# Weight pieces in the order of use at two stages' openings, a written-out end of the MLP, and a last turn's tail moved to DVE

## The chip, the cores and the metric

One core of one Trainium2 chip runs the whole program in one launch. The metric is the device time of an execution in microseconds; the time of a kernel is the median of its runs.

## The reference

Eight blocks of 512 rows by 512 columns pass through a decoder layer, all in float32:

```python
h = x + cosformer_attn(rmsnorm(x), qkv_w, qkv_b, out_w, out_b)     # causal, 16 heads of 32
m = gelu(rmsnorm(h) @ mlp_w1 + mlp_b1) @ mlp_w2 + mlp_b2           # 512 -> 2048 -> 512
x = layernorm(x + (h + m))
x = layernorm(x + cross_attn(ctx, x, mask))                        # 8 heads of 64, 1024 keys
xn = simple_rms_norm(x)
q = clip(round(xn * s), -128, 127) / s                             # s = 127 / max|xn| of the row
x = layernorm(x + q @ w_int8.T * weight_scale + bias)
```

## The kernel before

The program has four stages, one after the other, with all engines meeting between two stages: the attention (`attention_phase`), the MLP (`mlp_phase`), the projections for the cross attention (`projection_phase`) and the cross attention with the quantized product and the last norms (`cross_phase`). Each stage goes in turns over the eight blocks. In the attention, the projections and the cross stage the first and the last turn are written out and the others are a loop (`turn(0, first)`, a loop of `steady`, `turn(.., final)`); the MLP is one loop of eight turns.

The order of the work is written by hand for each engine. Engines meet through semaphores that count up: `wait_ge` waits for a count, `then_inc` raises it. DMAs are all issued from SyncE's queue (SP) in program order, so a load that waits for a semaphore holds back all loads behind it. Every product is made of three products of float32r halves: a value is rounded to a high half, and the difference from the value is its low half. So each weight passes through three steps before its first product: it is loaded into a staging slot, ScalarE rounds it into the high half (`w_rounded`), and DVE subtracts that from the staged value for the low half (`w_split`). The slot is free for the next load when DVE is done.

The attention's opening. X of block 0 is loaded, squared on ScalarE, scaled on DVE, turned by TensorE (L706) and evacuated into high and low halves (L491, L589). The weights come as ten pieces in two slots in the halves of `pT`: for each quarter of the rows of `qkv_w` a piece of 1024 columns (queries and keys) and one of 512 (values), then two pieces of `out_w`. ScalarE rounds them at L514, DVE takes the difference at L616. TensorE waits once for all ten (`pe.wait_ge(w_split, len(pieces))`), and then makes the values of four row tiles (L712 is the bias product that opens each), two chunks of keys and two of queries (L723 opens each).

The MLP's opening. H, the attention's result for block 0, is loaded first, then the two weight matrices in sixteen pieces of 512 KB in four slots; two slots lie in R, the tile of the residual, and two in HS, the tile of the scaled H. ScalarE (L955) and DVE (L977) take all sixteen pieces first. After them ScalarE squares H (L947), DVE forms the mean (L982), POOL its power of -1/2 (L915), and DVE scales H into HS (L985). TensorE turns it (L1028), ScalarE and DVE evacuate it (L951, L989), and the turns begin. A turn has sixteen column tiles g. `up(g)` makes twelve products into one of four banks, ScalarE applies the gelu (L965), DVE casts it to the high half (L1001), POOL makes the low half (L919), and `down(g)` adds twelve products to the four y banks, two steps behind `up`. During the loop POOL adds H and the bias to the residual R after g = 3 and 4, ScalarE squares the next block's H after g = 6, DVE scales it after g = 10, and TensorE turns it after `up(15)`. At the end of a turn DVE adds y to R, normalizes it (L124) with a power from POOL, and SP stores it. The eighth turn does the preparing steps too, for a block that isn't there (SP loads block 0 again).

The last turn of the cross stage has no heads left: only the tail of the last block's work stands in it, step after step. DVE adds y to the residual, measures and sums up; POOL takes the power (L117) and normalizes (x2, L124 through `ln_y["apply"]`); ScalarE squares (L1929); DVE and POOL form the rms; ScalarE scales and takes absolute values; DVE finds the step of quantization; POOL quantizes with two operations on each tile (L1879, L1883), each waiting for the one before; TensorE turns (L2116) and multiplies (L2127); DVE adds and measures; POOL normalizes (out, L124 again), and SP stores.

## Time and profile before

| what | us |
|---|---|
| median of 3 runs (lowest, highest) | 3413.93 (3410.53, 3416.77) |
| the profiled execution: device time | 3418.98 |
| its span, first to last instruction | 3417.1 |
| TensorE busy with products | 2942.9 (86%) |
| DVE busy | 1893.3 (55%) |
| ScalarE busy | 1640.9 (48%) |
| POOL busy | 1435.6 (42%) |

The mean granted clock of TensorE is 0.942 of full speed. All times in rows are microseconds from the first instruction of the span. PE is TensorE, ACT is ScalarE, DVE is VectorE, POOL is GpSimd, SPq is SyncE's queue. L12 is line 12 of the kernel's file; a name like `a_`, `m_`, `p_` or `c_` before a tile says which of the four stages it belongs to.

### The profile page before, as it was taken

How to read it: one execution, taken by the hardware profiler on the slowest of the kernel's cores; microseconds unless marked ns; L12 is line 12 of the kernel's file. 1: busy time of each engine (PE TensorE's matmuls, PEld its weight loads, DVE VectorE, ACT ScalarE, POOL GpSimd, SP SyncE). 2: the span in 40 equal slices, each digit the busy share in tenths (PEclk: the TensorE clock that was granted, in tenths of full speed). 3: DMA queues.
4: the chain of work that ended last, by engine and by line, in shares of the span. 5: the costliest groups of instructions: out<-in, count | busy, mean ns of one | idle time of the engine just before them, and what ended most of it. 6: DMA issues, size and time to landing. Idle time of an engine off the chain costs nothing. (4 is left out here: it accounts for less than half of the span.)

```text
span 3417.1 us, 45568 instructions
## 1 busy us (share of the span) xinstructions
PE 2942.9 (86%) x14128; PEld 2381.2 (70%) x14128; DVE 1893.3 (55%) x3147; ACT 1640.9 (48%) x2887; POOL 1435.6 (42%) x1104
## 2 busy tenths in 40 slices
PE   4888898887499999999499999939898898888883
PEld 3777777776388877888388888827676677677762
DVE  3665665665322112222356666538778778787782
ACT  2666666666311111111145455427656656666560
POOL 1676766677133333333134444310423433333334
PEclk9999999997699999999799999969999999999996
DMA  3343333333400111111237767665443444444441
GB/s 103 82 110 94 107 86 90 91 90 82 145 28 21 37 37 37 37 37 37 87 122 191 203 190 191 184 172 137 117 120 104 125 126 113 126 116 112 124 112 33
DMA packets 224671, 355.07 MB, mean 104 GB/s; under 512 B 27977, under 2 KB 96081, under 8 KB 224610
## 3 DMA queue, kind: packets, MB, share of 16 engines
q1 hardware_dynamic: 224610, 354.31, 36.7%
q8 instruction: 32, 0.52, 0.1%
q14 instruction: 29, 0.24, 0.0%
HBM read 194.82 MB, written 109.07 MB: 89 GB/s over the span
## 5 line engine op out<-in xcount | busy, mean ns | idle before, releaser
L461 POOL TENSOR_TENSOR a_pT_l<-a_pT,a_pT_h 128x512 fp32r<-128x512 f32 (+1 forms) x384 | 419.2, 1122 | 223.2 <-ACT a_pT_h L556 223.2
L1920 ACT ACTIVATE c_pT_h<-c_ps 128x512 fp32r<-128x512 f32 x512 | 304.0, 597 | 247.1 <-PE c_ps L2083 231.5
L1981 DVE TENSOR_TENSOR c_pT_l<-c_ps,c_pT_h 128x512 fp32r<-128x512 f32 x512 | 339.6, 682 | 78.5 <-ACT c_pT_h L1920 77.6
L965 ACT ACTIVATE m_g_f<-m_bank,m_b 128x512 f32<-128x512 f32 x128 | 88.0, 688 | 573.0 <-PE m_bank L134 573.0
L1001 DVE CAST m_g_h<-m_g_f 128x512 fp32r<-128x512 f32 x128 | 70.5, 556 | 516.6 <-ACT m_g_f L965 516.6
L1975 DVE TENSOR_REDUCE c_nmax<-c_ps 128x1 f32<-128x1024 f32 x260 | 315.6, 1214 | 54.6 <-PE c_ps L2076 54.6
L919 POOL TENSOR_TENSOR m_g_l<-m_g_f,m_g_h 128x512 fp32r<-128x512 f32 x128 | 165.9, 1298 | 395.9 <-DVE m_g_h L1001 395.9
L2083 PE MATMUL c_ps<-c_ident,c_pr 128*128 128x128 f32 x2048 | 314.5, 277 | 12.4 <-DVE c_oT L1993 8.9
L1910 ACT ACTIVATE c_pr<-c_ps,c_nmax 128x1024 f32<-128x1024 f32 x260 | 289.7, 1114 | 56.5 <-DVE c_nmax L1975 55.1
L2083 PEld LDWEIGHTS c_ps<-c_ident,c_pr 128*128 128x128 f32 x2048 | 257.1, 143 | 81.9 <-DVE c_oT L1993 10.5
L2092 PE MATMUL c_ps<-c_pT_l,c_VS 128*128 128x512 f32 x512 | 233.0, 455 | 93.4 <-DVE c_pT_l L1981 75.3
L556 ACT ACTIVATE a_pT_h<-a_pT 128x512 fp32r<-128x512 f32 (+1 forms) x384 | 189.3, 550 | 209.6 <-PE a_bank L782 180.1
L654 DVE TENSOR_TENSOR a_pT<-a_bank,a_table 128x512 f32<-128x512 f32 (+3 forms) x512 | 214.2, 482 | 30.2 <-PE a_bank L767 13.0
L132 PE MATMUL m_bank<-m_w_h,m_g_l 128*128 128x512 f32 x512 | 203.2, 397 | 2.7 <-POOL m_g_l L919 2.7
L2093 PE MATMUL c_ps<-c_pT_h,c_VS 128*128 128x512 f32 x512 | 205.4, 401 | 0.0
L132 PE MATMUL m_bank<-m_xT_h,m_w_l 128*128 128x512 f32 x512 | 203.5, 397 | 1.6 <-DVE m_xT_l L989 1.6
L133 PE MATMUL m_bank<-m_xT_l,m_w_h 128*128 128x512 f32 x512 | 203.2, 397 | 0.0
L134 PE MATMUL m_bank<-m_xT_h,m_w_h 128*128 128x512 f32 x512 | 203.2, 397 | 0.0
L133 PE MATMUL m_bank<-m_w_l,m_g_h 128*128 128x512 f32 x512 | 202.5, 396 | 0.0
L134 PE MATMUL m_bank<-m_w_h,m_g_h 128*128 128x512 f32 x512 | 202.3, 395 | 0.0
L2092 PEld LDWEIGHTS c_ps<-c_pT_l,c_VS 128*128 128x128 f32 x512 | 98.3, 192 | 149.1 <-DVE c_pT_l L1981 109.2
L1309 POOL TENSOR_TENSOR p_rms<-p_rms,p_minus_half 128x32 f32<-128x32 f32 x24 | 130.7, 5445 | 42.2 <-DVE p_rms L1446 42.2
(238 smaller groups left out, 7406.8 us busy)
## 6 DMA issues: line engine op xcount, KB each, us to landing
c_KS<-k_halves SPq DMA_DIRECT2D x67, 512.0 KB
c_VS<-v_halves SPq DMA_DIRECT2D x66, 512.0 KB, 4.8
v_halves<-p_V SPq DMA_DIRECT2D x16, 2048.0 KB, 7.2
c_QS<-q_halves SPq DMA_DIRECT2D x67, 256.0 KB
c_KM<-k_halves SPq DMA_DIRECT2D x67, 256.0 KB
a_QS<-a_q_h SPq DMA_DIRECT2D x256, 64.0 KB, 2.0
a_KS<-a_k_h SPq DMA_DIRECT2D x256, 64.0 KB, 2.0
k_halves<-p_kT_h SPq DMA_DIRECT2D x32, 512.0 KB, 7.9
```

What stands on the lines that cost most here:

```text
L132: pe.matmul(out, ll, rh, start=first, stop=False)
L133: pe.matmul(out, lh, rl, start=False, stop=False)
L134: return pe.matmul(out, lh, rh, start=False, stop=last)
L461: pool.tensor_tensor(pT_l[:, m % 2, piece(j)], pT[:, m % 2, piece(j)], pT_h[:, m % 2, piece(j)].bitcast(F32), ALU.subtract).then_inc(pl_re ...
L654: ins = dve.tensor_tensor(pT[:, m % 2, at:at + size], b[:, col:col + size], table[:, 0:size], ALU.mult)
L1910: act.activation(pr[:, m % 2, k, :], ps[:, b:b + 2, :].rearrange("p a k -> p (a k)"), ACT.Exp, bias=nmax[:, 0, at:at + 1], scale=-1.0, acc ...
L1920: act.activation(pT_h[:, (m * KT + k) % RING, :], bank[bank_of(n)], ACT.Copy).then_inc(ph_ready, 1)
L1975: dve.tensor_reduce(nmax[:, 0, at:at + 1], ps[:, b:b + 2, :].rearrange("p a k -> p (a k)"), AX, ALU.min)\
L1981: dve.tensor_tensor(pT_l[:, slot, :], bank[bank_of(n)], pT_h[:, slot, :].bitcast(F32), ALU.subtract)\
L2083: ins = pe.transpose(bank[b][:, t * P:(t + 1) * P], pr[:, m % 2, t, k * P:(k + 1) * P], ident[:, :])
L2092: pe.matmul(bank[7], v, pT_l[:, slot, :], start=k == 0, stop=False)
L2093: pe.matmul(bank[7], v, pT_h[:, slot, :], start=False, stop=k == KT - 1).then_inc(pv_done, 1)
```

## The change

Three parts of the program are touched.

In the attention's opening the weights come as sixteen pieces of 128 rows by 512 columns, in the order values, keys, queries, output; six slots stage them, five in `pT` and one in `c_f`. The first four loads go ahead of the bias loads. TensorE waits for the first four pieces ahead of the values, for eight ahead of the keys, for twelve ahead of the first queries, and for all of them at the first output product.

In the MLP's opening H is squared and scaled ahead of the weights, and staging uses a buffer of its own and R, not HS. The first four pieces (half of the columns of the first matrix) are split ahead of the turns, the other twelve inside the first turn, two after each of the gelus 0 to 5. TensorE waits for pieces where a product needs them. In the first turn the residual, the squares and the scaling are placed after g = 8, 11 and 13. The first and the last turn are written out, with a loop of six between them, and the last turn leaves out what prepares a next block.

In the cross stage's last turn the steps `x2`, `quantize` and `out` are DVE's.

The semaphores of the weight loads are shared by the first three stages, and each stage counts on from the loads of those before.

```diff
@@ attention_phase
+        V_SPLIT, K_SPLIT, Q_SPLIT = FT, 2 * FT, 3 * FT
         pieces = []
+        for c in (slice(2 * E, 3 * E), slice(E, 2 * E), slice(0, E)):
+            for f in range(FT):
+                pieces.append((qkv_w[f * P:(f + 1) * P, c], w_qkv_h[:, f, c], w_qkv_l[:, f, c]))
         for f in range(FT):
-            for c in (slice(0, SW), slice(SW, 3 * E)):
-                pieces.append((qkv_w[f * P:(f + 1) * P, c], w_qkv_h[:, f, c], w_qkv_l[:, f, c]))
...
+            pieces.append((out_w[f * P:(f + 1) * P, :], w_out_h[:, f, :], w_out_l[:, f, :]))
+        stage = [pT[:, :, :].rearrange("p a n -> p (a n)")[:, k * E:(k + 1) * E] for k in range(STAGES - 1)] + [c_f[:, :]]
...
-            sp.wait_ge(preset, PRESET)
-            for dst, vec in row_loads:
-                sp.dma_start(dst, vec.rearrange("(a e) -> a e", a=1)).then_inc(b_loaded, 16)
             for s, (src, hi, _) in enumerate(pieces):
-                if s >= 2:
-                    sp.wait_ge(w_split, s - 1)
-                sp.dma_start(staged(s, hi), src).then_inc(w_loaded[s % 2], 16)
+                if s == FT:
+                    sp.wait_ge(preset, PRESET)
+                    for dst, vec in row_loads:
+                        sp.dma_start(dst, vec.rearrange("(a e) -> a e", a=1)).then_inc(b_loaded, 16)
+                if s >= STAGES:
+                    sp.wait_ge(w_split, s - STAGES + 1)
+                sp.dma_start(staged(s), src).then_inc(w_loaded[s % STAGES], 16)
...
-            pe.wait_ge(w_split, len(pieces))
+            pe.wait_ge(w_split, V_SPLIT)
             pe.wait_ge(preset, PRESET + 6)
             pe.wait_ge(b_ready, 2)
             for t in range(TT):
                 project_values(t, bank_pre(f"v{t}"), count_pre(f"v{t}", 0))
+            pe.wait_ge(w_split, K_SPLIT)
             for c in range(2):
                 project_keys("k", c, bank_pre(f"k{c}"), count_pre(f"k{c}", 0))
+                if c == 0:
+                    pe.wait_ge(w_split, Q_SPLIT)
                 project_keys("q", c, bank_pre(f"q{c}"), count_pre(f"q{c}", 0))
@@ mlp_phase
-        stage = [buf[:, :, :].rearrange("p t e -> p (t e)").rearrange("p (s n) -> p s n", s=2)[:, s, :]
-                 for buf in (R, HS) for s in range(2)]
+        staging = sb("staging", [P, SLOTS // 2, SW])
+        stage = [buf.rearrange("p (s n) -> p s n", s=2)[:, s, :] for buf in
+                 (staging[:, :, :].rearrange("p s n -> p (s n)"), R[:, :, :].rearrange("p t e -> p (t e)")) for s in range(2)]
...
+        pieces = half[0] + lower[0:2] + half[1] + lower[2:]
+        EARLY = FT
+        during = {g: (EARLY + 2 * g, EARLY + 2 * g + 1) for g in range((len(pieces) - EARLY) // 2)}
+
+        def at(begins, what):
+            return {"residual": 8, "square": 11, "scale": 13}[what] if begins else {"residual": 3, "square": 6, "scale": 10}[what]
+        def split_for_up(g):
+            return EARLY if g < GT // 2 else EARLY + 2 + FT
+        def split_for_down(g):
+            piece = g * E // SW
+            return EARLY + (piece if piece < 2 else FT + piece) + 1
...
@@ ScalarE
-            for s, (_, hi, _) in enumerate(pieces):
-                act.wait_ge(w_loaded[s % SLOTS], 16 * (s // SLOTS + 1))
-                act.activation(hi, staged(s, hi), ACT.Copy).then_inc(w_rounded, 1)
             square(0)
+            for s in range(EARLY):
+                weight_high(s)
             for f in range(FT):
                 evacuate(f, full[4 + f], start[4 + f] + 1, 0)
...
                     act.activation(g_f[:, g % RING, :], bank[bank_of(n)][:, :], ACT.Gelu_apprx_tanh, bias=b1[:, g:g + 1])\
                        .then_inc(free[bank_of(n)], 1)
-                    if g == 6:
+                    if begins:
+                        for s in during.get(g, ()):
+                            weight_high(s)
+                    if g == at(begins, "square") and not ends:
                         square(i + 1)
@@ VectorE
             scale(0)
+            for s in range(EARLY):
+                weight_low(s)
             for f in range(FT):
                 evacuate_low(f, 0)
...
                     dve.tensor_copy(g_h[:, g % RING, :], g_f[:, g % RING, :]).then_inc(gh_ready, 1)
-                    if g == 10:
+                    if begins:
+                        for s in during.get(g, ()):
+                            weight_low(s)
+                    if g == at(begins, "scale") and not ends:
                         scale(i + 1)
@@ TensorE
-            pe.wait_ge(w_split, len(pieces))
-            with turns(nc, pe, 0, B) as i:
+            def turn(i, begins, ends):
...
+                    if begins and g in (0, GT // 2):
+                        pe.wait_ge(w_split, split_for_up(g))
...
                 def down(g):
+                    if begins:
+                        pe.wait_ge(w_split, split_for_down(g))
...
-                    if g == GT:
+                    if g == GT and not ends:
                         for f in range(FT):
                             n = f"x{f}"
                             transposes(f, i + 1, count(n, i))
...
+            turn(0, True, False)
+            with turns(nc, pe, 1, B - 1) as i:
+                turn(i, False, False)
+            turn(B - 1, False, True)
@@ cross_phase, VectorE (on POOL the same three have "and work is not final")
+                    elif what == "x2" and work is final:
+                        ln_y["apply"](dve, XB[:, m, :], XB[:, m, :], m, j).then_inc(x2_ready, 1)
+                    elif what == "quantize" and work is final:
+                        if m == 0:
+                            dve.wait_ge(xs_ready, j * TT + TT)
+                            dve.wait_ge(step, j * S + TT + 4)
+                        dve.tensor_scalar(XN[:, m, :], XN[:, m, :], small[:, 3, m:m + 1], ROUND, ALU.mult, ALU.add)\
+                           .then_inc(step, 1)
+                        dve.wait_ge(step, j * S + TT + 5 + m)
+                        dve.tensor_scalar(XN[:, m, :], XN[:, m, :], -ROUND, 127.0, ALU.add, ALU.min).then_inc(q_ready, 1)
+                    elif what == "out" and work is final:
+                        ln_z["apply"](dve, XB[:, m, :], XB[:, m, :], m, j).then_inc(out_ready, 1)
```

## Rows read from the trace of the kernel before

**Rows 1.** Waits of TensorE: who waited for whom, us in total, times, longest us

```profile
PE m_bank L1028 <- DVE m_HS L985: 48.4, 1, 48.4
...
PE c_ps L2116 <- POOL c_XN L1883: 34.3, 1, 34.3
...
PE a_bank L712 <- DVE a_w_out_l L616: 31.5, 1, 31.5
```

**Rows 2.** Timeline, attention's opening: start, length, instruction, count, idle time before and its end

```profile
17.70 1.56 ACT L514 ACTIVATE a_w_qkv_h<-a_pT 128x1024 fp32r<-128x1024 f32 x2
...
20.34 1.83 DVE L616 TENSOR_TENSOR a_w_qkv_l<-a_pT,a_w_qkv_h 128x1024 fp32r<-128x1024 f32 x2
25.32 1.57 ACT L514 ACTIVATE a_w_qkv_h<-a_pT 128x1024 fp32r<-128x1024 f32 x2 [6.05 <-DMA a_pT<-in_L_attn_qkv_w]
...
45.94 1.23 DVE L616 TENSOR_TENSOR a_w_out_l<-a_pT,a_w_out_h 128x1024 fp32r<-128x1024 f32 x1 [0.53 <-ACT a_w_out_h L514]
...
47.63 0.77 PE L712 MATMUL a_bank<-a_biases,a_ones_top 128*128 128x512 f32 x1 [31.50 <-DVE a_w_out_l L616]
...
61.55 0.40 PE L723 MATMUL a_bank<-a_ones,a_biases 128*128 128x512 f32 x1
```

**Rows 3.** Groups by form and the staging tile's landings, 0 to 50 us

```profile
L616 DVE TENSOR_TENSOR a_w_qkv_l<-a_pT,a_w_qkv_h 128x512 fp32r<-128x512 f32 x4 | 2.7, 685 | 0.0
...
DMA to landing us min/median/max: 3.4/3.7/4.6
```

**Rows 4.** Timeline, MLP's opening

```profile
880.99 2.41 DVE L977 TENSOR_TENSOR m_w_l<-m_R,m_w_h 128x1024 fp32r<-128x1024 f32 x2 [15.38 <-ACT m_w_h L955]
...
906.74 0.61 ACT L947 ACTIVATE m_squares<-m_H 128x512 f32<-128x512 f32 x1
...
909.82 0.17 DVE L982 TENSOR_SCALAR m_ms<-m_ss 128x4 f32<-128x4 f32 x1 [1.72 <-ACT m_squares L947]
911.22 1.67 DVE L985 TENSOR_SCALAR m_HS<-m_H,m_rstd 128x512 f32<-128x512 f32 x4 [1.23 <-POOL m_rstd L915]
...
918.29 0.77 PE L132 MATMUL m_bank<-m_xT_h,m_w_l 128*128 128x512 f32 x1 [1.61 <-DVE m_xT_l L989]
```

**Rows 5.** H's first load: its issue, and KB and us to landing

```profile
L887 SPq DMA_DIRECT2D m_H<-h_rows x1: 435/435/435, 870.8 to 870.8; - x1
...
m_H<-h_rows SPq DMA_DIRECT2D x1, 1024.0 KB, 7.7
```

**Rows 6.** Timeline, MLP's end

```profile
1647.95 1.91 PE L1028 MATMUL m_bank<-m_ident,m_HS 128*128 128x128 f32 x16
...
1649.32 2.73 DVE L989 SCALAR_TENSOR_TENSOR m_xT_l<-m_bank,m_w_norm,m_xT_h 128x512 fp32r<-128x512 f32 x4 [2.65 <-ACT m_xT_h L951]
...
1660.39 1.92 DVE L124 TENSOR_SCALAR m_R<-m_R,m_m_norm_mean_var,m_m_norm_rstd 128x512 f32<-128x512 f32 x4 [1.12 <-POOL m_m_norm_rstd L117]
```

**Rows 7.** Timeline, the cross stage's last turn

```profile
3355.88 8.26 POOL L124 TENSOR_SCALAR c_XB<-c_XB,c_c_y_mean_var,c_c_y_rstd 128x512 f32<-128x512 f32 x4 [0.21 <-POOL c_c_y_rstd L117]
...
3364.70 0.19 ACT L1929 ACTIVATION_READ_ACCUMULATOR c_scratch<-c_XB 128x1 f32 x1
...
3373.36 0.69 POOL L1879 TENSOR_SCALAR c_XN<-c_XN,c_small 128x512 f32<-128x512 f32 x1 [0.78 <-issue]
...
3382.96 1.92 POOL L1883 TENSOR_SCALAR c_XN<-c_XN 128x512 f32<-128x512 f32 x1 [0.20 <-POOL c_XN L1879]
...
3404.22 8.25 POOL L124 TENSOR_SCALAR c_XB<-c_XB,c_c_z_mean_var,c_c_z_rstd 128x512 f32<-128x512 f32 x4 [0.22 <-POOL c_c_z_rstd L117]
```

**Rows 8.** Timeline, two casts of turn 0; tile view, POOL's additions (ns min/median/max, starts)

```profile
935.00 0.43 DVE L1001 CAST m_g_h<-m_g_f 128x512 fp32r<-128x512 f32 x1 [5.16 <-ACT m_g_f L965]
940.79 1.29 DVE L1001 CAST m_g_h<-m_g_f 128x512 fp32r<-128x512 f32 x1 [5.36 <-ACT m_g_f L965]
...
L929 POOL TENSOR_TENSOR m_R<-m_R,m_H x4: 1286/1290/1297, 936.8 to 940.5; 128x512 f32<-128x512 f32 x4
```

**Rows 9.** Windows: PE, PEld, DVE, ACT, POOL busy (x), PEclk, DMA share, GB/s

```profile
820.00:840.00 20.00, 14.19 (x53) 11.93 (x53) 12.56 (x19) 15.54 (x29) 19.59 (x19) 0.67 0.15 36
```

More of the change, by code:

```diff
@@ L183, in attention_phase @@
     closing = [(f"y{t}", t) for t in range(TT)]
-    full, free, start = banks
+    full, free, start, w_loaded, _ = banks
     bank_pre, count_pre, _, _ = plan_banks(opening, start)
@@ L802, in _ @@
                 project_out(t, bank_end(f"y{t}"), count_end(f"y{t}", 0))
-    return after
+    return after, [(len(pieces) - s + STAGES - 1) // STAGES for s in range(STAGES)]
 def mlp_phase(nc, sem, banks, x, h_d, norm2_w, mlp_w1, mlp_b1, mlp_w2, mlp_b2, ident_d, x1_d):
@@ L812, in mlp_phase @@
     fills += [(f"y{t}", t) for t in range(TT)]
-    full, free, start = banks
+    full, free, start, w_loaded, loads = banks
     bank_of, count, count_first, after = plan_banks(fills, plus(start, fills_of(4 + f for f in range(FT))))
+    after = [n - (4 <= k < 4 + FT) for k, n in enumerate(after)]
     with ExitStack() as ctx:
@@ L1070, in _ @@
                         down(g - LAG)
-    return after
+            turn(0, True, False)
+            with turns(nc, pe, 1, B - 1) as i:
+                turn(i, False, False)
+            turn(B - 1, False, True)
+    return after, [n + (len(pieces) - s + SLOTS - 1) // SLOTS for s, n in enumerate(loads)]
 def projection_phase(nc, sem, banks, x1_d, ctx_d, a, ident_d, q_d, k_d, v_d):
@@ L1105, in plan @@
         return order, fills, uses
-    full, free, start = banks
+    full, free, start, w_loaded, loads = banks
     opening = [(f"l{f}", 4 + f) for f in range(FT)]
@@ L1883, in turn @@
                         pool.tensor_scalar(XN[:, m, :], XN[:, m, :], -ROUND, 127.0, ALU.add, ALU.min).then_inc(q_ready, 1)
-                    elif what == "out":
+                    elif what == "out" and work is not final:
                         ln_z["apply"](pool, XB[:, m, :], XB[:, m, :], m, j, on_pool).then_inc(out_ready, 1)
```

106 lines of the change are left out of this document (61 added, 45 removed).

## Prediction

> **What bounds the kernel now.** I read the waits of TensorE first, over the whole span. Three of its longest idle stretches are single ones: 48.4 us before the transposes L1028, 34.3 us before L2116, 31.5 us before the first product L712 [rows 1]. They lie at the MLP's opening, in the last turn of the cross stage and at the attention's opening. Nothing else runs on TensorE in such a gap, so whatever opens it earlier moves all that follows. The question for each gap is what ended last in it; for that I read the timeline of each place.
>
> In the attention's opening [rows 2], V's first product starts at 47.63 although the inputs were turned long before: TensorE waits for all ten weight pieces. ScalarE rounds a pair from 17.70, then waits 6.05 us for the next; DVE's last difference starts at 45.94. The loads go round in two slots, each freed only by DVE's difference. In the MLP's opening [rows 4], ScalarE and DVE take sixteen pieces first, and H's squares begin only at 906.74; TensorE's first product up(0) is at 918.29. H had been loaded since 878.5: issued at 870.8 and landed 7.7 us later [rows 5]. In the tail of the last turn [rows 7], three steps of four tiles each run on POOL with no other work beside them, and ScalarE, TensorE and the store wait for them in turn.
>
> **Attention's opening, part by part.** The weights now come as sixteen pieces of 128x512: V's four, K's four, Q's four, output's four. They use six slots, so V's four and two of K are issued at once. V's first four loads go ahead of the six short bias loads in SP's queue. The bias rows are needed by ScalarE's copy that ends as the weights begin at 17.70; V lands far earlier too, since a 256 or 512 KB piece took 3.4 to 4.6 us to land [rows 3]. I cost both at nothing: some 7 us of other work on ScalarE cover them.
>
> ScalarE starts its first piece at 17.70 as before. DVE starts its first difference at 20.34, after the bias differences. A 128x512 difference takes 0.685 us [rows 3]: four end at 20.34 + 2.74 = 23.08. Before, DVE's last one (1.23 us from 45.94) ended at 47.17 and the product came at 47.63, 0.46 later; I keep that. V starts at 23.54: 47.63 - 23.54 = **24.1 us** earlier. Neighbours overlap a little (a pair of three times these columns took 1.83 [rows 2]), which could make it 24.3.
>
> What is late next? K's third piece needs a slot that DVE frees at 21.0; with 4.6 us to land [rows 3] and 0.7 each for ScalarE and DVE it is split at 27.0, K's fourth 0.7 later, Q's last two about 31. V's products occupy TensorE for 61.55 - 47.63 = 13.92 us [rows 2], that is to 37.5, and Q's first product is 3 us later. So K and Q have 9 us in hand each. ScalarE and DVE take all sixteen pieces before they empty V's banks; I reach some 35 us for the last, where V, K0 and Q0 have six banks of their own and the seventh product needs one back at about 43. The output weights are waited for only in the second turn. Nothing is lost here; if the slots turned at the old pace (6.05 us for a pair of 768 KB, ten pieces of 256 KB left) the last piece would be ready at 23 + 20 = 43, and the loss a few us.
>
> **MLP's opening.** H is scaled first, from a buffer that is no longer staging. ScalarE squares from 878.6, as H lands. From first square to DVE's mean took 909.82 - 906.74 = 3.08, from there to the scaling 1.40, four scalings 1.67 [rows 4]: H is scaled at 884.8. Then DVE takes four pieces, a pair in 2.41, so 4.9 with hand-overs: 889.7. (The first piece was ready for DVE at 880.99 [rows 4]; the fourth is wanted only near 888.) The sixteen transposes from 884.9 (1.91 us at full rate [rows 6], twice that at half) fit under that with ScalarE's evacuation. Four low evacuations remain, 2.73 [rows 6]: 892.5. up(0) starts at 892.6 against 918.29: **25.7 us** earlier. Bounds: 1 us less if ScalarE's evacuations are late, 3 us less if H lands with the next pieces, 0.5 more.
>
> Twelve pieces move into turn 0, two after each of the first six gelus. The first of them must be split before down(0), which comes two products after gelu 0 gets its input; a step of an up and a down product took 5.8 us from cast to cast [rows 8], so that is 5.8 us too. The gelu, one piece on ScalarE, the cast of 0.43 and one difference of 1.23 [rows 4, 8] take under 4. Later pieces land 4 to 5 us after a slot is freed (up to 4.6 in [rows 3]; H, twice as large, 7.7). By that schedule down(0) has 2 us in hand and the later ones 5 or more. SP's load of x for turn 0 now waits for the last split, near 923; POOL adds it only after gelu 8, near 938. POOL's adds, ScalarE's squares and the scaling of the next H move to g = 8, 11 and 13: eight of POOL's additions at 1.29 [rows 8], H's 7.7 us and four squares, 21 us in all, stand against seven steps of 5.8 us from g = 8 to the transposes after g = 15. I cost the move at nothing; without that cover, the next turn's transposes would wait and a turn would lose the lateness itself.
>
> **MLP's end.** The last turn no longer squares, scales, loads and turns a block that nobody uses. On TensorE that is 16 transposes between two products: 1.91 us [rows 6], of which the end of the last overlaps the next product, so some 1.7. DVE's additions follow the last products closely, so **1.7 us** reach the end. The other engines' part lay beside products and is worth nothing, and the late load of H was done long before the barrier.
>
> **The tail.** DVE normalizes four tiles in 1.92 us in the MLP [rows 6]; POOL takes 8.26 and 8.25 here [rows 7].
> x2: POOL's scalings began at 3355.88, 0.21 after its power, and ScalarE's last square ended at 3364.70 + 0.19 = 3364.89. On DVE the first tile is there at 3356.2, then four squares bound the step, 3.08: 3359.3. **5.6 us.**
> Quantization: 3373.36 to 3382.96 + 1.92 = 3384.88 on POOL. On DVE, which starts no later, eight operations of 0.42 to 0.48 (the scalings of [rows 4, 6]) and four waits for the own result, at most POOL's 0.20 [rows 7], take 3.4 to 4.6; with 4.1 it ends at 3377.5. **7.4 us.**
> Output: 3404.22 + 8.25 = 3412.47 against 3404.0 (0.22 less) + 1.92 = 3405.9. **6.5 us.** In all **19.5 us**, between 18.8 and 20.3. DVE has nothing else to do in these stretches, and POOL's additions of the bias end before quantization starts.
>
> **Sum.** 24.1 + 25.7 + 1.7 + 19.5 = 71.0. The profiled execution had a span of 3417.1 in 3418.98 us; it becomes 3346.1 in 3348.0. The median of the runs is 5.05 us below the profiled time, so I forecast 3413.93 - 71.0 = **3342.9 us**. Below 0.2% (6.8 us) I could not tell a change here from none.
>
> **The rivals.**
> 1. *Turn 0 of the MLP becomes DVE's.* A cast took 0.43 us at 935.00 and 1.29 us at 940.79, while POOL's additions ran from 936.8 on [rows 8]: three times as long. Each of the first six steps now has a cast and two differences on DVE, 2.9 us, beside one difference of POOL, as long as its additions (1.29). If all of it went three times slower, 8.7 us a step against TensorE's 2.9 to 5.8, six steps would last 52 us against TensorE's 28 or so, and 24 of the 25.7 us would be given back: 3366.9. Against it: POOL works about 1.3 us in each step, so at most that share is slowed. The Trainium skill has this rule ("GPSIMD Engine Reference", section Key points: POOL shares its SBUF interfaces with DVE and collides with instructions that read two SBUF inputs, as these differences do); the trace agrees with it for the cast, and by it alone rival 1 would be the likelier case.
> 2. *Attention's products start early but stand.* If K or Q is late by the whole gain, the 24.1 us return: 3367. The 6.05 us pairs speak for slow slots, the 9 us in hand against it.
> 3. *The moves do nothing.* V's product could still wait for something else than V's weights, up(0) for something that comes with the last piece, and the tail for POOL's powers: about 3414. The rows show each of these ready early.
> 4. *Slower, by the clock.* In a stretch where TensorE worked 14.19 of 20 us its granted clock was 0.67 [rows 9]. If waits in the MLP's turn 0 held it at 1.2 GHz, half, that turn (16 steps of 5.8 us, 93 us) would take 93 more and the sum would be +22: 3436. It decides from 71 us on, four fifths of that turn; my schedule shows no wait in it.
> 5. *More than the sum*, by stalls that I don't see (loop boundaries, better overlap): 3332.
>
> **How the numbers follow.** Forecast 0.82, its own range 3335 to 3351. Rival 1: 0.05; rival 2: 0.04; rival 3: 0.015; rival 4: 0.015; rival 5: 0.04; two half-sized losses together near 3356: 0.02. The range 3331 to 3357 takes in the forecast's bounds, rival 5 and partial losses, and leaves out rivals 1 to 4 in full (0.12) and some more. Faster: all but rivals 3 and 4, 0.97; same 0.015; slower 0.015.
>
> **What would show it.** In the profile after: L712's first product near 23.5 and no wait of TensorE before its K products; DVE's differences done by 35; up(0) some 22 us after the issue of H's first load (870.8 to 892.6 in the times of before), where it is 47 now; no TensorE wait on weights in turn 0; no L1028 in the last turn; L124 on DVE in the tail at 0.48 and the last turn's stretch from the y products to the store some 20 us shorter. A granted clock below 1 in turn 0, or casts of over 1 us between the first gelus, would make it wrong.

## The result, and the profile after

The changed kernel's median is 3354.44 us over four runs (3348.86 to 3357.51), against 3414.53 for the kernel before over four; the ratio is 0.9822, 95% interval 0.9806 to 0.9838. It is faster by 60 us. The forecast was 3342.9 with a range of 3331 to 3357: the sign and the range hold, and the likeliest value was 11.5 us too low, outside the forecast's own range of 3335 to 3351. The question of this study is therefore where some 10 of the 71 us forecast went.

The profiled execution after has a span of 3355.7 us in 3357.51, at a mean granted clock of 0.949; it is 61.4 shorter than that of before. The waits of TensorE, in the columns of [rows 1]:

```profile
PE c_ps L2198 <- DVE c_XN L2111: 20.7, 1, 20.7
...
PE m_bank L1091 <- DVE m_HS L1036: 20.0, 1, 20.0
...
PE a_bank L711 <- DVE a_w_qkv_l L615: 7.2, 1, 7.2
...
PE c_ps L132 <- issue: 4.1, 1, 4.1
```

The three long single waits of [rows 1] are still there, but each is shorter: 34.3 became 20.7 in the tail, 48.4 became 20.0 at the MLP's opening, 31.5 became 7.2 at the attention's. The fourth line is new: in the last turn of the cross stage TensorE stood for 4.1 us before a product, and no other engine had kept it waiting.

The attention's opening, as a timeline; compare [rows 2]:

```profile
17.92 2.69 ACT L513 ACTIVATE a_w_qkv_h<-a_pT 128x512 fp32r<-128x512 f32 x5
...
20.55 3.10 DVE L615 TENSOR_TENSOR a_w_qkv_l<-a_pT,a_w_qkv_h 128x512 fp32r<-128x512 f32 x5
...
23.52 0.77 PE L711 MATMUL a_bank<-a_biases,a_ones_top 128*128 128x512 f32 x1 [7.17 <-DVE a_w_qkv_l L615]
...
33.34 0.69 DVE L615 TENSOR_TENSOR a_w_out_l<-a_pT,a_w_out_h 128x512 fp32r<-128x512 f32 x1 [0.67 <-ACT a_w_out_h L513]
...
37.38 0.40 PE L722 MATMUL a_bank<-a_ones,a_biases 128*128 128x512 f32 x1
```

V's first product comes at 23.52, the last piece is split at 34.0, and the first product of the keys follows at 37.38 without a wait. The MLP's opening; compare [rows 4, 5]:

```profile
848.85 0.44 SPq L911 DMA_DIRECT2D m_H<-h_rows  x1
...
856.51 0.63 ACT L982 ACTIVATE m_squares<-m_H 128x512 f32<-128x512 f32 x1 [34.63 <-DMA m_H<-h_rows]
...
859.59 0.17 DVE L1033 TENSOR_SCALAR m_ms<-m_ss 128x4 f32<-128x4 f32 x1 [16.03 <-ACT m_squares L982]
...
860.99 1.68 DVE L1036 TENSOR_SCALAR m_HS<-m_H,m_rstd 128x512 f32<-128x512 f32 x4 [1.23 <-POOL m_rstd L945]
...
862.58 2.35 DVE L1027 TENSOR_TENSOR m_w_l<-m_staging,m_w_h 128x1024 fp32r<-128x1024 f32 x2
...
864.85 2.35 DVE L1027 TENSOR_TENSOR m_w_l<-m_R,m_w_h 128x1024 fp32r<-128x1024 f32 x2
...
867.12 2.72 DVE L1040 SCALAR_TENSOR_TENSOR m_xT_l<-m_bank,m_w_norm,m_xT_h 128x512 fp32r<-128x512 f32 x4
...
870.20 0.48 PE L132 MATMUL m_bank<-m_xT_h,m_w_l 128*128 128x512 f32 x1 [3.74 <-DVE m_xT_l L1040]
```

From the issue of H's load to up(0) are 21.35 us now, 47.5 before [rows 4, 5]. The tail of the last turn; compare [rows 7]:

```profile
3314.16 1.92 DVE L124 TENSOR_SCALAR c_XB<-c_XB,c_c_y_mean_var,c_c_y_rstd 128x512 f32<-128x512 f32 x4 [1.15 <-POOL c_c_y_rstd L117]
...
3317.71 0.19 ACT L1999 ACTIVATION_READ_ACCUMULATOR c_scratch<-c_XB 128x1 f32 x1
...
3326.25 0.48 DVE L2108 TENSOR_SCALAR c_XN<-c_XN,c_small 128x512 f32<-128x512 f32 x1
...
3329.34 0.43 DVE L2111 TENSOR_SCALAR c_XN<-c_XN 128x512 f32<-128x512 f32 x1
...
3348.97 1.91 DVE L124 TENSOR_SCALAR c_XB<-c_XB,c_c_z_mean_var,c_c_z_rstd 128x512 f32<-128x512 f32 x4 [1.13 <-POOL c_c_z_rstd L117]
3350.91 0.40 SPq L1884 DMA_DIRECT2D out<-c_XB  x1
```

To find the missing part I took the same event in both timelines, from the beginning to the end, and subtracted the starts. A number that falls from one line to the next is time given back between the two.

| event | before | after | earlier by |
|---|---|---|---|
| V's first product | 47.63 | 23.52 | 24.11 |
| first load of the MLP | 868.15 | 846.11 | 22.04 |
| up(0) | 918.29 | 870.20 | 48.09 |
| last store of the MLP | 1662.33 | 1612.29 | 50.04 |
| first store of the cross stage | 2525.62 | 2475.74 | 49.88 |
| seventh store of the cross stage | 3324.62 | 3279.28 | 45.34 |
| y0's addition in the last turn | 3342.40 | 3300.75 | 41.65 |
| last store | 3412.50 | 3350.91 | 61.59 |

The four parts gain 24.11, 26.05, 1.95 and 19.94, which is 72.05. The losses lie between the edited places: 2.07 in the attention's turns, 4.54 in six turns of the cross stage, 3.69 at the entry of its last turn; from the MLP's last store to the first store of the cross stage it is 0.16. That makes 61.6.

The entry of the last turn shows what the new wait is. TensorE, changed kernel, at the first products of y:

```profile
3290.74 0.77 PE L132 MATMUL c_ps<-c_wo_h,c_oT_l 128*128 128x512 f32 x1 [3.59 <-POOL c_oT_l L1926]
...
3291.73 0.63 PE L134 MATMUL c_ps<-c_wo_h,c_oT_h 128*128 128x512 f32 x1
3296.50 0.80 PE L132 MATMUL c_ps<-c_wo_h,c_oT_l 128*128 128x512 f32 x1 [4.15 <-issue]
```

The fourth product reads the same two tensors as the first and writes the same bank; nothing that it needs was late. The loop over the turns 1 to 7 has ended just before the first of these products, and the code from here on is entered for the first time.

The other loss is of another kind. Windows from the first to the seventh store of the cross stage, in the columns of [rows 9], for three kernels: changed, before, and the run e8 below, whose cross stage is the changed kernel's, instruction for instruction:

```profile
2475.74:3279.28 803.54, 715.77 (x3745) 564.91 (x3744) 626.93 (x967) 506.63 (x912) 286.22 (x210) 0.97 0.42 118
```

```profile
2525.62:3324.62 799.00, 710.67 (x3739) 560.04 (x3738) 626.19 (x966) 505.95 (x912) 287.15 (x210) 0.98 0.43 118
```

```profile
2498.55:3292.15 793.60, 705.21 (x3737) 555.25 (x3736) 625.99 (x966) 506.14 (x910) 287.40 (x210) 0.99 0.44 119
```

DVE's work is the same to 1 us. TensorE is busy 715.77, 710.67 and 705.21 us, at a mean granted clock of 0.97, 0.98 and 0.99, and the stretch is 803.54, 799.00 and 793.60 us long: in these three it goes with TensorE's busy time and clock. The attention's 2.07 us are another matter, and the last part of this document comes back to them.

### The profile page after: what moved, and what is told of

It is laid out like the page before. It is cut to its first block and busy times, and to the rows that moved or that the text cites. A ratio compares the mean times of both kernels' runs of the same rounds, so it can differ in the third digit from the quotient of the medians.

```text
span 3355.7 us, 45344 instructions
## 1 busy us (share of the span) xinstructions
PE 2943.0 (88%) x14112; PEld 2379.8 (71%) x14112; DVE 1900.6 (57%) x3160; ACT 1625.4 (48%) x2874; POOL 1408.1 (42%) x1087
## 5 line engine op out<-in xcount | busy, mean ns | idle before, releaser
L2165 PEld LDWEIGHTS c_ps<-c_ident,c_pr 128*128 128x128 f32 x2048 | 258.6, 144 | 83.0 <-issue 11.5
```

Source lines behind the costliest of these rows:

```text
L2165: ins = pe.transpose(bank[b][:, t * P:(t + 1) * P], pr[:, m % 2, t, k * P:(k + 1) * P], ident[:, :])
```

## The experiments

My theory: the four parts add up as forecast, and the missing 10 us are (a) a stall of TensorE at a place in its instruction stream that the longer MLP code has moved to the exit of cross's loop, and (b) turns whose length differs from execution to execution with the granted clock. The rivals: the parts cost each other something, DVE and POOL get in each other's way in the MLP's turn 0 (rival 1 of the prediction), or the stall belongs to the new tail. All kernels compute the whole output; the edits move or repeat work.

| run | median us (lowest to highest) | ratio to before, 95% | stall at y |
|---|---|---|---|
| e1 attention alone | 3393.12 (3391.0 to 3396.83) | 0.9930, 0.9917 to 0.9943 | none |
| e2 MLP alone | 3392.85 (3384.53 to 3402.04) | 0.9933, 0.9916 to 0.9951 | 3.17 |
| e3 tail alone | 3399.36 (3390.01 to 3406.31) | 0.9942, 0.9929 to 0.9955 | none |
| e4 changed, 128 waits | 3348.06 (3344.58 to 3350.53) | 0.9798, 0.9785 to 0.9811 | none |
| e5 changed again | 3351.58 (3348.12 to 3362.29) | 0.9804, 0.9774 to 0.9834 | 3.60 |
| e6 changed, 256 waits | 3353.89 (3348.53 to 3366.16) | 0.9813, 0.9784 to 0.9842 | none |
| e7 doubled differences | 3356.23 (3349.55 to 3360.84) | 0.9811, 0.9783 to 0.9840 | 3.06 |
| e8 MLP, all pieces first | 3379.59 (3368.69 to 3386.43) | 0.9886, 0.9860 to 0.9911 | 2.51 |
| e9 changed, 512 waits | 3373.27 (3369.96 to 3376.73) | 0.9876, 0.9858 to 0.9895 | 3.04 |
| e10 before, 126 waits | 3419.63 (3412.12 to 3429.82) | 1.0001, 0.9983 to 1.0019 | 2.77 |
| e11 attention, all first | 3361.83 (3357.18 to 3372.94) | 0.9842, 0.9820 to 0.9864 | 2.83 |
| e12 changed, 24 waits | 3350.61 (3342.71 to 3353.34) | 0.9796, 0.9776 to 0.9817 | none |

The kernel before stood beside them with medians of 3417.7 to 3418.3.

### e1 to e3: one part at a time

Each takes the changed text of one stage into the kernel before; where the stages share semaphores, the older ones count on:

```diff
-                act.wait_ge(w_loaded[s % SLOTS], 16 * (s // SLOTS + 1))
+                act.wait_ge(w_loaded[s % SLOTS], 16 * (loads[s % SLOTS] + s // SLOTS + 1))
```

> Kernel before with the attention edits alone (weights in the order V, keys, queries, output weights through six slots, products beginning with the first pieces); MLP, projection and cross as before. Theory (the parts add up; what is missing in the whole is a stall of the tensor engine at cross's last turn and turns of attention and cross that run a little longer at a lower granted clock): the first V product 24.1 us earlier, 22 to 24 us off the median, and no stall behind the third y product of cross's last turn, since the tensor engine's stream ahead of it is as long as before. Rival (the parts cost each other): the lone gain is the full 24.1 or more and the loss shows only where all parts stand together. Rival (the six slots or the new order cost the turns): the gain is 18 us or less, lost in attention's own turns.

> Kernel before with the MLP edits alone (first half of the upper weights ahead, the other twelve pieces inside turn 0, first and last turn written out). Theory: up(0) 26 us and the first store of the result 28 us earlier, but the tensor engine's longer stream moves the code of cross's last turn, so a stall of about 4 us labelled issue stands behind the third y product there as in the changed kernel: 22 to 25 us off the median. Rival (the stall has another cause, such as the tail on the vector engine): no stall, 27 to 28 us off. Rival (vector and GpSimd engines get in each other's way in turn 0): the second turn begins less than 24 us earlier.

> Kernel before with the edits of cross's last turn alone (normalisation, quantisation and output of the last tile group on the vector engine in place of GpSimd). Theory: from y0's add to the last store 50.2 us in place of 70.1, no stall behind the third y product, 19 to 20 us off the median. Rival (the stall comes with the tail's code, which is shorter on GpSimd and longer on the vector engine): a stall of about 4 us there and 15 to 16 us off.

By ratio the three gain 0.70%, 0.67% and 0.58% of 3417.9: 23.9, 22.9 and 19.8 us, 66.6 together, each within the theory's bounds. The difference of the medians says 24.8, 25.0 and 18.5, just outside them, and the intervals leave 4 to 6 us either way, so the medians don't decide. In the timelines V's first product came 24.57 earlier in e1. In e2 up(0) came 26.27 earlier and the MLP's last store 28.23, but 0.68 of each was there at the MLP's first load, ahead of any edit: the opening gained 25.59. The tail from y0's addition to the last store took 49.89 in place of 70.10 in e3. In the whole the same stretches gain 24.11, 26.05 and 19.94, so the parts don't cost each other anything there. But of e1's 24.57 us only 20.64 are left at the MLP's first load: the attention's turns lost 3.93. And the stall comes with the MLP, not with the tail. In e2, TensorE at the first products of y:

```profile
3302.32 0.77 PE L132 MATMUL c_ps<-c_wo_h,c_oT_l 128*128 128x512 f32 x1 [3.59 <-POOL c_oT_l L1921]
...
3303.74 0.63 PE L132 MATMUL c_ps<-c_wo_h,c_oT_l 128*128 128x512 f32 x1
3307.54 0.59 PE L133 MATMUL c_ps<-c_wo_l,c_oT_h 128*128 128x512 f32 x1 [3.17 <-issue]
```

It stands one product later than in the changed kernel. In the built programs, with a product counted as a weight load and a multiplication, the first product of y is TensorE's instruction 9,667 in e2 and 9,670 in the changed kernel, since the attention's edit adds three instructions that wait. The stall comes four products, eight instructions, after 9,667 and three products, six instructions, after 9,670: at 9,675 and 9,676. It stands still in the stream while the code moves past it.

e3 also bears on (b): before its first edited instruction the attention took longer than in the kernel before, with the same code. Window from V's first product to the MLP's first load, of before and of e3:

```profile
47.63:868.15 820.52, 712.22 (x3312) 594.14 (x3312) 477.86 (x799) 511.36 (x948) 547.15 (x487) 0.92 0.34 91
```

```profile
47.25:878.91 831.66, 723.30 (x3312) 603.38 (x3312) 478.77 (x799) 511.33 (x948) 547.21 (x487) 0.91 0.33 90
```

Same instructions, 11.1 us longer, and TensorE busy 11.1 us longer at a lower clock, the others as before. This was the slowest of e3's six runs, 7 us above their median.

### e4 to e6: moving the code past the stall

Waits on a count long reached, ahead of cross's first turn (e4; e6 has 257 in place of 129, e12 25); e5 is the changed kernel itself.

```diff
             pe.wait_ge(wo_split, FT)
-            pe.wait_ge(preset, 4)
+            for _ in range(129):
+                pe.wait_ge(preset, 4)
```

> Changed kernel with 128 more waits of the tensor engine, on a semaphore that has long reached its value, ahead of cross's first turn: the same work, with the code behind it 128 instructions further on. Theory (the stall of 4.15 us hangs on where cross's last turn stands in the instruction stream): the stall behind the third y product goes or moves to another place in the stream, and with it gone the median is about 4 us below the changed kernel's 3354.4, at 3350. Rival (something else holds the tensor engine there, such as the clock or a buffer): the stall stays with 4.1 us and the median stays within 1 us of the changed kernel's.

> The changed kernel once more, as the yardstick for the three runs beside it on the same chip. Theory: the stall labelled issue stands behind the third y product of cross's last turn again, with 4.15 us give or take 0.3, since it comes with the place of the code and not by chance; the median lies between 3350 and 3357 and 4 to 6 us above that of the kernel with 128 waits (3348.1 on another chip). Rival (chance): no stall, or one of another length or place.

> Changed kernel with 256 more satisfied waits of the tensor engine ahead of cross's first turn, twice the shift of the run with 128. Theory: if instructions come in blocks of 256, a shift by a whole block changes nothing, so the stall stands behind the third y product again with about 4.1 us and the median is within 1 us of the changed kernel's beside it, some 5 us above the run with 128 waits. Rival (the waits themselves remove the stall, by their number or their time, not by the place they give the code): no stall behind the third product, median near 3348 as with 128 waits. The Trainium skill, page Runtime: NRT & Kernel Launch, section Instruction fetch mechanics, has instructions fetched in blocks of 256; by that rule the first of the two holds.

e4: no stall. The y products follow each other, as here at the fourth of them:

```profile
3285.61 0.63 PE L134 MATMUL c_ps<-c_wo_h,c_oT_h 128*128 128x512 f32 x1
3286.04 0.63 PE L132 MATMUL c_ps<-c_wo_h,c_oT_l 128*128 128x512 f32 x1
```

e5: the stall is back at the same product; its length, 3.60 us, is not as constant as I expected (0.3 either way), and in all runs with it is 2.51 to 4.15. The median is 3.5 us above that of e4, not 4 to 6. e6 went against my expectation: no stall, though 256 more waits should have moved the code by 256 instructions. They had not. The built program puts two such waits into one instruction, so e4 moved the code by 64 and e6 by 128. e6 also shows the price of such waits: TensorE's idle stretch before cross's first scores, which ends with a DMA after 6.8 us in the changed kernel, took 13.5, or 53 ns a wait, and the first store came 6.4 us later.

### e9, e10, e12: the place itself

e9 puts the waits at the start of cross's tensor program; e10 is the edit of e4 with 127 in the kernel before.

```diff
+            for _ in range(512):
+                pe.wait_ge(loaded, 16 * len(consts))
             pe.wait_ge(w_whole, 1)
```

> Changed kernel with 512 satisfied waits at the start of cross's tensor program, where that engine is idle for 40 us. The built program holds two such waits in one instruction, so the runs with 128 and 256 waits moved the code behind by 64 and 128 instructions, and this one by 256. Theory (the stall stands at a fixed place of the stream, once in every 256 instructions, and costs time only where such a place comes within some 5 us of the loop's exit): the stall is back behind the third y product, 2.5 to 4.2 us long, and the median lies near 3353, as in the changed kernel's nine runs. Rival (a longer stream behind the MLP removes the stall at any length): no stall there, as with 128 and 256 waits.

> The kernel before, otherwise untouched, with 126 satisfied waits ahead of cross's first turn: 63 instructions more, which puts the fourth y product of its last turn at the same place within 256 instructions as in the changed kernel. Theory (the place of the code alone makes the stall): a stall labelled issue behind the third y product, 2.5 to 4.2 us, which the kernel before doesn't have, and a median 3 to 6 us above that of the kernel before. Rival (the stall needs something of the change, such as the unrolled turns of MLP or the tail on the vector engine): no such stall, and a median within 2 us of that of the kernel before.

> Changed kernel with 24 satisfied waits ahead of cross's first turn, 12 instructions more, which puts the place of the stall six instructions ahead of the loop's end. Theory: the crossing then comes inside the loop's last pass, where the tensor engine waits 3.6 us for GpSimd anyway, so no stall is left behind the y products: median 3346 to 3350, as with 128 waits, and below both kernels. Rival (a place in the loop's tail costs in every pass, since what is brought in ahead is the loop's head): a stall of 2 to 4 us at the end of each of the seven passes, and a median 10 to 25 us above the changed kernel's.

With a shift of 256 the stall is back behind the third product of y (e9), and the kernel before, which never had one, gets it at the same product when the same place is put there (e10):

```profile
3305.64 0.63 PE L134 MATMUL c_ps<-c_wo_h,c_oT_h 128*128 128x512 f32 x1
3309.31 0.80 PE L132 MATMUL c_ps<-c_wo_h,c_oT_l 128*128 128x512 f32 x1 [3.04 <-issue]
```

```profile
3330.49 0.63 PE L134 MATMUL c_ps<-c_wo_h,c_oT_h 128*128 128x512 f32 x1
3333.89 0.80 PE L132 MATMUL c_ps<-c_wo_h,c_oT_l 128*128 128x512 f32 x1 [2.77 <-issue]
```

So neither the MLP's unrolled turns nor the tail is needed for it, only the distance. In the built programs the stall of e10 comes at instruction 8,140 and that of e9 at 9,932; from the changed kernel's 9,676 these are six blocks of 256 below and one above. The Trainium skill has a rule that fits ("Runtime: NRT & Kernel Launch", section Instruction fetch mechanics): instructions are brought in by blocks of 256, one after the other, and a taken branch breaks that order. The traces agree with the 256: shifts of 0 and 256 show the stall, 12, 64 and 128 don't. They don't show the taken branch as the cause: here the loop's branch back had just not been taken.

The fetches themselves are in the traces. The DMA view lists a queue of kind `instruction` (packets, MB, share of 16 engines); for the whole changed kernel, and for 3293.9 to 3295.2 alone, inside its stall:

```profile
q8 instruction: 38, 0.62, 0.1%
```

```profile
q8 instruction: 1, 0.02, 5.7%
```

A packet has 16 KB, and 38 of them are as many as TensorE's 9,868 instructions have whole blocks of 256; in the kernel before it is 32 packets for 8,269 instructions. In each of the 14 profiles one such packet starts 1.6 to 3.2 us after the first product of y. In the eight with a stall it lies inside it, and TensorE goes on 1.2 to 1.5 us after its end. In the other six the products follow each other past it. So TensorE waits for its next instructions, and it has to wait only where the boundary of a block stands so close behind the exit that the packet comes too late. What a packet holds isn't recorded; that it is the awaited block follows from time and place.

Three expectations on medians failed. e9's is 20 us above the theory's: its waits were not hidden, TensorE's idle stretch there grew from 40.0 to 67.6 us. e10's ratio of 1.0001 leaves room for 6 us either way, so the 2.77 us in its trace can't be read from its median. e12, with 12 instructions more, has no stall at the y products and none in the loop's seven passes either; its median, 3350.61, is 0.6 above the band I gave. e4 and e12 are the fastest kernels of the study, at 0.9798 and 0.9796. Ten runs of these two have a median of 3348.86, nine of the changed kernel 3352.76; the 3.9 us between them are about the stall's length, though the intervals overlap.

### e7 and e8: the MLP's turn 0

```diff
+                            _, hi, lo = pieces[s]
+                            dve.wait_ge(w_rounded, s + 1)
+                            dve.tensor_tensor(lo, staged(s, hi), hi.bitcast(F32), ALU.subtract).then_inc(once, 1)
+                            dve.wait_ge(once, s - EARLY + 1)
                             weight_low(s)
```

> Changed kernel with the twelve weight differences that the vector engine makes inside MLP's turn 0 done twice each, the result the same. It prices the margin by which rival 1 of the prediction (turn 0 bound by the vector engine) failed. Theory: each up or down pair gives a g step of 5.6 us; two differences of 1.57 us and a cast of 0.55 fill 3.7 of it, so there were 1.9 us to spare in each step; doubled they fill 6.8, over by 1.2 in each of six steps, so turn 0 grows by some 7 us less what the ring of buffers takes up: the second turn's X load 3 to 7 us later and the median 3 to 7 above the changed kernel's. Rival (the vector engine was already the limit in turn 0): the whole doubled work shows, 12 x 1.57 = 19 us later. Rival (far from the limit): under 1 us.

In e8, `EARLY = len(pieces)`, and the two functions that say how many pieces a product waits for return that number too.

> Changed kernel with all 16 MLP pieces split ahead of turn 0 again, but H's scaling and transposes still ahead of them in the queues and the new slots kept: only the overlap of twelve pieces with turn 0 is undone. Theory (H's place and the overlap give the 26 us of the opening together): the last difference ends about as long after MLP's first load as before (38.6 us), the low evacuations follow it in 3 to 4 us, so the first up product comes 42 us after MLP's first load, 18 us later than in the changed kernel and 8 us earlier than before; turn 0 itself unchanged, so the median is 18 us above the changed kernel's, near 3372. Rival (the pieces inside turn 0 cost it something): turn 0 gets shorter by 1 us or more, and the median is less than 17 us above.

e7: from up(0) to the second turn's load of x are 105.47 us, 104.32 in the changed kernel. DVE's differences there take 34.9 us in place of 18.5, and these 16.4 us more cost 1.15: DVE had more to spare than I reckoned from single steps, and rival 1 was far off. (The median is 4.7 us above that of e5, which would fit the theory, but the runs of each spread over 11 us or more.) The contention that rival 1 builds on is real, goes both ways, and is a delay rather than a factor. In the changed kernel's turn 0, timelines of DVE and of POOL:

```profile
879.82 3.44 DVE L1027 TENSOR_TENSOR m_w_l<-m_R,m_w_h 128x1024 fp32r<-128x1024 f32 x2
883.19 0.41 DVE L1055 CAST m_g_h<-m_g_f 128x512 fp32r<-128x512 f32 x1
883.64 1.23 DVE L1027 TENSOR_TENSOR m_w_l<-m_staging,m_w_h 128x1024 fp32r<-128x1024 f32 x1
```

```profile
876.04 1.30 POOL L949 TENSOR_TENSOR m_g_l<-m_g_f,m_g_h 128x512 fp32r<-128x512 f32 x1 [15.08 <-DVE m_g_h L1055]
879.98 2.20 POOL L949 TENSOR_TENSOR m_g_l<-m_g_f,m_g_h 128x512 fp32r<-128x512 f32 x1 [2.63 <-DVE m_g_h L1055]
883.68 2.34 POOL L949 TENSOR_TENSOR m_g_l<-m_g_f,m_g_h 128x512 fp32r<-128x512 f32 x1 [1.50 <-DVE m_g_h L1055]
```

Of the pair of DVE from 879.82 the first took 1.21, as without POOL in [rows 4] (a pair in 2.41), and the second 2.31; POOL's difference beside them took 2.20 in place of 1.30. At 883.64 DVE's took 1.23 and POOL's 2.34. So of two that meet, one keeps its pace and the other ends 0.9 to 1.1 us late. The casts at 0.41 say nothing about this: here POOL's difference waits for the cast, so the two don't meet. Where casts do meet POOL's additions, now after g = 8, they took 1.47 at 920.33 and 1.27 at 925.93, as in [rows 8]. Rival 1's "three times as long" was a delay of about 0.9 us on a short instruction, which the prediction carried over to long ones as a factor. And that cast reads one tensor, so it was no instance of the rule of two inputs that the prediction set beside it; the differences, which read two, are.

e8: up(0) comes 46.9 us after the MLP's first load (42 expected, 24.1 in the changed kernel, 50.1 before). So of the 26 us, H's earlier place, with the new slots, gives 3.2 and the overlap with turn 0 gives 22.9; I had said 8 and 18. The reason is on DVE:

```profile
861.10 1.67 DVE L1036 TENSOR_SCALAR m_HS<-m_H,m_rstd 128x512 f32<-128x512 f32 x4 [1.23 <-POOL m_rstd L945]
862.69 2.35 DVE L1027 TENSOR_TENSOR m_w_l<-m_staging,m_w_h 128x1024 fp32r<-128x1024 f32 x2
...
890.30 2.72 DVE L1040 SCALAR_TENSOR_TENSOR m_xT_l<-m_bank,m_w_norm,m_xT_h 128x512 fp32r<-128x512 f32 x4
```

With H first, the first difference starts 16.3 us after the MLP's first load (846.44), not 12.8 [rows 4], and the last ends 5 us later than I took. Turn 0 has the same length with the pieces inside (104.32) as without (104.91): they are carried for nothing. The median is 28 us above that of e5, more than the 23 of the timelines; the rest lies in the spread of both.

### e11: the attention's early beginning undone

```diff
-        V_SPLIT, K_SPLIT, Q_SPLIT = FT, 2 * FT, 3 * FT
+        V_SPLIT, K_SPLIT, Q_SPLIT = 4 * FT, 4 * FT, 4 * FT
```

> Changed kernel in which the tensor engine again waits for all sixteen attention pieces before its first V product: the order V, keys, queries, output and the six slots stay, and only the early beginning is undone. Theory (pieces in time, then the early beginning, make the 24 us): the last difference ends at 34.0 us as in the changed kernel, so the first V product comes there at 34.2, 10.7 us later than in the changed kernel and 13.4 earlier than before; the median is 9 to 11 us above the changed kernel's, at 3363. Rival (early products slow the loads or splits behind them): the last difference ends earlier than 33 us, and less than 9 us are lost.

```profile
31.42 1.35 DVE L615 TENSOR_TENSOR a_w_out_l<-a_pT,a_w_out_h 128x512 fp32r<-128x512 f32 x2 [0.62 <-ACT a_w_out_h L513]
...
33.23 0.76 PE L711 MATMUL a_bank<-a_biases,a_ones_top 128*128 128x512 f32 x1 [17.23 <-DVE a_w_out_l L615]
```

V comes at 33.23, 9.7 us later than in the changed kernel and 14.4 earlier than before; the last difference ends at 32.8, not 34.0, so of the rival its first half holds: with the early products the last piece is 1.2 us later, which nobody waits for, and 0.35 of that is there at the first difference, ahead of any product. Smaller pieces through six slots are thus worth 14.4 of the 24.1 us, the early beginning 9.7. The median, 3361.83, is 9.1 above that of the changed kernel's nine runs.

## Why the prediction was right, and what it missed

**Attention's opening: right.** 24.1 forecast, 24.11 measured, and no product that waits for a piece behind it: Q's last piece was split at 30.7 (about 31 forecast), the last of all at 34.0 (35). Rival 2 is out.

**MLP's opening: right.** 25.7 forecast, 26.05 measured. The steps agree singly: 3.08 from the first square to the mean, 1.40 to the scaling, 2.72 for the low evacuations. Turn 0 has no wait of TensorE for weights and no clock held at half, as the windows of its first 45 us say:

```profile
870.20:893.00 22.80, 22.80 (x91) 18.32 (x92) 14.15 (x13) 11.97 (x14) 7.30 (x5) 0.93 0.55 188
893.00:915.00 22.00, 22.00 (x96) 17.66 (x95) 7.69 (x8) 5.85 (x8) 5.03 (x4) 1.00 0.21 76
```

I had called a granted clock below 1 in turn 0 a sign of being wrong. By the letter it is there, 0.93 in the first 22.8 us, but the kernel before has 0.92 in the same stretch, so the sign was badly chosen: both begin the turn after an idle stretch. Moving the residual, the squares and the scaling cost nothing: the second turn's load of x came 48.32 earlier, up(0) 48.09. Rivals 1 and 4 are out.

**MLP's end: right.** 1.7 forecast, 1.95 measured.

**The tail: right in sum, with errors that cancel.** 19.5 forecast, 19.94 measured: from POOL's power to the last square 4.3 (5.6 forecast), quantization 8.0 (7.4), from the second power to the store 5.4 (6.5), and 2.2 in the steps between. I had let DVE follow the power as closely as POOL does, after 0.21 and 0.22 [rows 7]; it takes 1.15 and 1.13, and [rows 6] had it: 1.12. Quantization was faster than I took, since the waits for the own result all but vanish: a pair takes 0.86 from start to start, four end at 3329.77. The 2.2 us came where nothing was edited: 1.0 from y0's addition to the power, 1.05 from the last quantization to the second power, 0.1 between. The tail's mean granted clock was 0.74 in place of 0.67; that the clock shortened these steps is likely, not shown.

**The sum: this step failed.** "24.1 + 25.7 + 1.7 + 19.5 = 71.0" adds four gains and takes all between them as unchanged. Three terms were missing there. That the range held is in part luck: it was made wide enough for partial losses, but for other ones ("two half-sized losses", 0.02).

*The entry of cross's last turn, 3.69 us.* Written-out turns make TensorE's program longer, and that moved a place that comes every 256 instructions to just behind the loop's exit, where TensorE waits 2.5 to 4.2 us for its next instructions. Shown: it goes when the code is moved (e4, e6, e12), comes back after 256 (e9), and can be put into the kernel before (e10). I had named loop boundaries only as something that could make the kernel faster. Without the stall the ratio is 0.9796 to 0.9798, some 69 us off the 3417.9 beside it, 2 short of the forecast. But the changed kernel run again (e5) is 66.7 us off the kernel before beside it, against 60.1 in the first set, so what is missing of the 71 is 4 to 11 us by the set of runs.

*The attention's last turn, 1.8 of its 2.07 us.* Here TensorE was busy for less time and at a higher mean clock than before, as the window of the changed kernel says beside that of the kernel before under e3:

```profile
23.52:846.11 822.59, 710.24 (x3312) 591.07 (x3312) 485.48 (x811) 516.90 (x958) 546.76 (x488) 0.93 0.35 95
```

So the clock isn't the reason. The time from the last but one group of output products to the last grew from 83.37 to 85.17, and in it DVE stood labelled issue, in the kernel before and in the changed one:

```profile
793.23 0.69 DVE L681 TENSOR_TENSOR a_R<-a_bank,a_R 128x512 f32<-128x512 f32 x1 [1.47 <-issue]
```

```profile
769.01 1.09 DVE L653 TENSOR_TENSOR a_pT<-a_bank,a_table 128x384 f32<-128x384 f32 x3 [2.49 <-issue]
```

These are instructions 449 and 450 of DVE's program. The six more weight pieces moved DVE's code by six, the place stayed, and in the changed kernel it fell ahead of a step that TensorE then waits for, 1.56 us. All ten profiles with the attention's edit have it there (2.05 to 2.49 us, the stretch at 84.7 to 85.2); the four without have it at the addition (1.47 to 1.53, the stretch at 81.8 to 83.4). In the ten a packet of a second instruction queue, q14, lies inside it; in the four one is under way as it begins. It looks like the same stall on another engine, but no run moved DVE's code alone, so that is argued.

*The turns of the cross stage, 4.54 us in the profiled pair.* TensorE was busy longer there at a lower mean clock. With one and the same cross code this stretch took 793.60 us in e8 and 803.47 in e5, and one attention took 820.52 and 831.66, so a difference of this size needs no edit. But it isn't shown to be chance: the two profiles of the changed kernel itself agree (803.54 and 803.47), and of the nine profiles of the changed kernel and its variants six took 800.5 to 804.4, where those of the kernel before, e10 and the single parts took 795.6 to 799.0. What sets the clock stays open, and so does how much of the 4.54 us the change has on it.

## What to carry to other kernels

Weights that are cut to the order of use let an opening begin with its first piece; what that is worth can be reckoned to half a microsecond from the rows of the engines that split them. Code that is written out is not free where it isn't run: look behind the exits of loops, on every engine whose program grew, for an idle time that nothing explains and a packet of the instruction queue inside it, and move the code by a few instructions before drawing other conclusions. Compare the timelines event by event: a sum of local gains is met locally, and the rest is in the stretches between.

## What was unexpected in the hardware

A stall of TensorE of 2.51 to 4.15 us in eight profiles, always within one instruction of the same place modulo 256 of its stream, always ended 4.1 to 5.8 us after the first product behind the loop's exit, and always 1.2 to 1.5 us after a 16 KB packet of the instruction queue. DVE has such an idle time too, 1.47 to 2.49 us, in all fourteen. Satisfied waits of TensorE cost about 53 ns each (13.5 us for 256). Of a DVE and a POOL instruction that met in the MLP's turn 0, one kept its time and the other ended 0.7 to 1.1 us late, whichever it was; casts of 0.43 so became 1.27 to 1.47. And some 800 us of the same cross code differed by 10.8 us between programs, at mean granted clocks of 0.97 to 0.99.
